# Values in five padded units, router logits through column groups, and a new order of the work

**Trace summary.** One profiled execution on the slowest core, in us unless ns is written; L12 is line 12 of the kernel. 1 busy time (PEld: TensorE's weight loads), 2 busy tenths in 40 slices (PEclk: granted clock), 3 DMA queues, 4 the chain that ended last, 5 costly groups with the idle time before them and its releaser, 6 DMA issues.

```text
span 584.8 us, 12112 instructions
## 1 busy us (share of the span) xinstructions
PE 540.2 (92%) x3636; PEld 443.5 (76%) x3636; DVE 403.5 (69%) x1290; ACT 370.2 (63%) x971; POOL 279.2 (48%) x287
## 2 busy tenths in 40 slices
PE   4899799999999995997999999999899899999997
PEld 2467778777886874887889788888799798886665
DVE  2485785998796996674488554667644569676997
ACT  1374797668875683964488999877586346442111
POOL 2000100755717337037675577767777766765000
PEclk9999899999999998899999999999999999999999
DMA  6226933547525519488765654677965998983773
GB/s 223 84 31 162 330 80 81 156 119 234 143 68 192 150 47 153 108 275 256 223 191 151 195 161 151 190 231 155 246 173 159 315 324 270 301 305 106 303 240 115
DMA packets 97975, 108.16 MB, mean 185 GB/s; under 512 B 42724, under 2 KB 85228, under 8 KB 97240
## 3 DMA queue, kind: packets, MB, share of 16 engines
q1 hardware_dynamic: 85624, 77.88, 46.7%
q0 software_dynamic: 12288, 29.51, 14.7%
HBM read 56.29 MB, written 48.55 MB: 179 GB/s over the span
## 4 chain that ended last, share of the span: by engine, by line
PE 60%; SPq 10%; ACT 9%; DMA 8%; DVE 5%; issue 4%; POOL 3%; another core or an unknown queue 2%; DVEq 0%; POOLq 0%; ACTq 0%
PE bank L1275 37%; PE bank L1497 7%; SPq L592 5%; PE bank L1449 4%; ACT soft L774 4%; PE bank L1351 4%; PE bank L1471 3%; DMA x_in<-in_x 3%; POOL ys L1248 3%; SPq L581 2%; PE bank L1339 2%; DMA ys<-x_res 2%; DMA soft<-ys 1%; DVE st L896 1%
## 5 line engine op out<-in xcount | busy, mean ns | idle before, releaser
L1248 POOL DMA_INDIRECT ys<-y_sb,early x144 | 145.1, 1007 | 65.7 <-issue 38.7
L1238 POOL DMA_INDIRECT xs<-xrow,slot x112 | 111.3, 993 | 98.3 <-DVE slot L1065 66.4
L774 ACT ACTIVATE soft<-soft,nmx 128x77 f32<-128x77 f32 x512 | 132.7, 353 | 17.6 <-DVE nmx L945 17.4
L1275 PE MATMUL bank<-v_blk,soft 128*128 128x136 f32 x640 | 82.4, 286 | 4.5 <-DMA v_blk<-v_scr 3.2
L1275 PEld LDWEIGHTS bank<-v_blk,soft 128*128 128x128 f32 x640 | 79.0, 195 | 8.3 <-issue 4.4
L1275 PE MATMUL bank<-x_t,w_up 128*128 128x128 f32 x576 | 75.0, 277 | 2.6 <-DVE w_up L1155 2.6
L1275 PEld LDWEIGHTS bank<-x_t,w_up 128*128 128x128 f32 x576 | 71.8, 192 | 5.6 <-issue 3.9
L1497 PE MATMUL bank<-w_ffn,hid 128*128 x288 | 74.1, 387 | 1.0 <-issue 0.6
L1230 POOL TENSOR_TENSOR rstd<-ve,neg_half 128x2 f32<-128x2 f32 (+1 forms) x24 | 20.2, 844 | 93.4 <-DVE ve L903 93.2
L936 DVE SCALAR_TENSOR_TENSOR soft<-bank,am_b 128x308 f32<-128x308 f32 x128 | 54.6, 469 | 8.7 <-PE bank L1339 4.3
L1155 DVE COPY w_up<-w_ffn 128x256 f32 x144 | 39.3, 316 | 30.7 <-PE bank L1275 21.6
(11 more groups left out here) (113 smaller groups left out, 807.4 us busy)
## 6 DMA issues: line engine op xcount, KB each, us to landing
early<-xs SPq DMA_DIRECT2D x144, 129.0 KB, 2.6
soft<-ys SPq DMA_DIRECT2D x28, 640.0 KB, 6.5
xrow<-xrow SPq DMA_DIRECT2D x28, 384.0 KB, 4.0
xs<-in_pad SPq DMA_DIRECT2D x34, 129.0 KB
x_in<-in_x SPq DMA_DIRECT2D x8, 512.0 KB, 4.3
w_ffn<-in_wffn SPq DMA_DIRECT2D x1, 4096.0 KB, 13.7
ys<-x_res SPq DMA_DIRECT2D x7, 512.0 KB, 4.5
out_rows<-xn SPq DMA_DIRECT2D x28, 128.0 KB
```

Of the source, the lines that this page charges most:

```text
L774: last = nc.scalar.activation(s, s, ACT.Exp, bias=nmx[:, r, HPC * c + h:HPC * c + h + 1])
L1238: nc.gpsimd.indirect_dma_start(xs[s][:, :], bass.IndirectOffsetOnAxis(ap=slot[:, n % 2, t, k:k + 1], axis=0), xrow[:, n % 2, t, k, :], Non ...
L1248: nc.gpsimd.indirect_dma_start(ys[s][:, :], bass.IndirectOffsetOnAxis(ap=xg[:, q % XG, b, E:E + 1].bitcast(U32), axis=0), y_sb[:, q % YR, ...
L1275: mm = nc.tensor.matmul(dst, lhs, rhs, start=k == 0, stop=k == len(pairs) - 1)
```

**Timings so far.**

| what | value |
|---|---|
| time, median of 3 (lowest to highest) | 595.84 us (591.95 to 596.55) |
| time of the profiled execution | 586.62 us |
| its span | 584.8 us |
| TensorE matmul (PE) busy | 540.2 us, 92% |
| TensorE weight load (PEld) busy | 443.5 us, 76% |
| VectorE (DVE) busy | 403.5 us, 69% |
| ScalarE (ACT) busy | 370.2 us, 63% |
| GpSimd (POOL) busy | 279.2 us, 48% |
| share of the closing chain: PE, SP's queue, ACT, DMA | 60%, 10%, 9%, 8% |

**Reference program.**

```python
# x (16, 256, 256), ctx (16, 77, 256), E = 256, 16 heads of 16, 2 shared and 16 routed experts of width 128, top 4
h = layernorm(x)
q, k, v = h @ Wq.T + bq, ctx @ Wk.T + bk, ctx @ Wv.T + bv       # split into 16 heads
probs = softmax(q @ k.T * D ** -0.5 + attn_mask (+ padding mask))  # 256 x 77 per head
x = x + tanh(g_xattn) * ((probs @ v) @ Wo.T + bo)
h = layernorm(x)
shared = gelu(h @ shared_up) @ shared_down                       # 2 experts, all tokens
p = softmax(h @ router_w.T)                                      # 16 logits per token
gate = top 4 of p
routed = (gelu(h @ routed_up) * gate) @ routed_down              # 4 experts per token
x = x + tanh(g_ffn) * (shared + routed)
```

**Change tried.**

1. Values: before, 8 units, each of two batches of 77 rows (77 of 128 partitions). After, 5 units of up to 256 rows of the context, in chunks of 128 rows; the last unit has 128 and 80 rows. A unit is stored by two DMAs, one per chunk, into a scratch whose rows are 272 elements apart instead of packed. A batch may now need two units before its blocks can be loaded.
2. Router logits: before, the tokens are the stationary side (128x128) and the router's weights the moving one, 16 columns. After, the weights are stationary, padded from 16 to 32 columns, and the 128 tokens of a tile move; each of the four tiles writes its own 32 partitions of the bank. ScalarE then copies the 128x128 result to SBUF, TensorE transposes it, and VectorE goes on from there.
3. The numbers of all steps of all engines are new, so every order and the banks are new. The numbers of the sync engine were made with issue lengths measured on its queue.

```diff
@@ -72,7 +72,9 @@
 
 
 KW = [412, 410, 410]
-V_UNITS = B // BPG
+
+V_ROWS = 2 * P
+V_UNITS = -(-CTX // V_ROWS)
 VB = 2
 
 
...
 DUE = {
     "PE": {
-        "K": (708, 848, 1249, 1735, 4696, 9503,),
-        "V": (988, 1949, 2253, 2426, 2643, 2890, 3234, 3473,),
...
+        "K": (675, 815, 2070, 2284, 2424, 2564,),
+        "V": (955, 1290, 1551, 2778, 2995,),
...
     "SP": {
-        "XIN": (0, 1672, 4318, 9961, 14094, 17976, 24471, 26730,),
...
-        "KOUT": (1588, 3688, 10339,),
-        "VOUT": (1630, 2638, 3520, 3562, 4234, 4276, 4696, 5662,),
-        "KB": (1084, 1714, 2680, 4360, 6458, 6794, 10003, 10863, 13120, 14507, 17136, 18063, 22220, 22640, 27846,
-            29480,),
-        "VB": (3016, 3730, 5158, 5954, 8195, 9457, 11199, 13590, 14934, 17472, 18913, 24614, 25202, 28492, 32762,
-            34958,),
...
+        "XIN": (338, 3436, 6131, 10543, 14206, 16737, 23462, 27539,),
...
+        "KOUT": (1051, 6176, 8795,),
+        "VOUT": (1618, 2527, 2644, 7045, 7162,),
+        "KB": (1096, 1735, 4201, 5569, 7279, 7697, 9490, 11653, 13153, 14251, 17716, 18135, 24128, 24547, 29056,
+            30614,),
+        "VB": (2761, 3526, 4934, 6266, 8116, 9908, 11019, 13571, 14834, 17082, 19210, 22432, 25838, 26473, 31255,
+            34570,),
...
-         "X2": "ACT", "R": "DVE", "RK": "DVE", "U": "ACT", "W": "DVE", "DU": "ACT", "DW": "DVE", "TURN": "ACT", "UP": "ACT"}
+         "X2": "ACT", "R": "ACT", "RT": "DVE", "RK": "DVE", "U": "ACT", "W": "DVE", "DU": "ACT", "DW": "DVE", "TURN": "ACT", "UP": "ACT"}
 
 
...
-        v_scr = dram("v_scr", [V_UNITS, S, 2 * E])
+        v_scr = dram("v_scr", [CTX, E + D])
...
-        w_rt = sb("w_rt", [P, C * N_ROUTED])
+        w_rt = sb("w_rt", [P, C * RW])
...
+        lg_t = bv_b[:, 0:P]
...
+        def value_chunks(i):
+
+            return [(r0, min(P, CTX - r0), j) for j, r0 in enumerate(range(V_ROWS * i, min(V_ROWS * (i + 1), CTX), P))]
+
...
             def store_values(i):
                 wait_free(sp, ("V", (i,)))
-                sp.dma_start(v_scr[i], v_st[0:S, i % VB, :]).then_inc(v_stored[i % VB], 16)
+                for r0, n, j in value_chunks(i):
+                    sp.dma_start(v_scr[r0:r0 + n, 0:E], v_st[0:n, i % VB, j * E:(j + 1) * E]).then_inc(v_stored[i % VB], 16)
 
...
-                sp.wait_ge(v_stored[i % VB], 16 * (i // VB + 1))
-                v_b = v_scr[i][:, j * E:(j + 1) * E].rearrange("s (c d) -> s c d", c=C)
+                for i in range(b * S // V_ROWS, (b * S + S - 1) // V_ROWS + 1):
+                    sp.wait_ge(v_stored[i % VB], 32 * (i // VB + 1))
+                v_b = v_scr[b * S:(b + 1) * S, 0:E].rearrange("s (c d) -> s c d", c=C)
...
+            def take_logits(n):
+                u = ("R", (n,))
+                if n == 0:
+                    for i in range(V_UNITS):
+                        wait_free(act, ("V", (i,)))
+                wait_full(act, u)
+                nc.scalar.activation(lg_t[:, :], bank(u)[:, 0:P], ACT.Copy).then_inc(bank_free[BANK[u]], 1)
+
...
-                nc.vector.tensor_tensor(v_st[0:S, i % VB, :].rearrange("p (j n) -> p j n", j=2),
-                                        bank(u)[0:S, :].rearrange("p (j n) -> p j n", j=2),
-                                        bc_mid(bv_b[0:S, :], 2), ALU.add).then_inc(bank_free[BANK[u]], 1)
+                chunks = value_chunks(i)
+                if chunks[-1][1] == P:
+                    last = nc.vector.tensor_tensor(v_st[:, i % VB, :].rearrange("p (j n) -> p j n", j=2),
+                                                   bank(u)[:, :].rearrange("p (j n) -> p j n", j=2), bc_mid(bv_b[:, :], 2),
+                                                   ALU.add)
+                else:
+                    for r0, n, j in chunks:
+                        last = nc.vector.tensor_tensor(v_st[0:n, i % VB, j * E:(j + 1) * E],
+                                                       bank(u)[0:n, j * E:(j + 1) * E], bv_b[0:n, :], ALU.add)
+                last.then_inc(bank_free[BANK[u]], 1)
...
             def shift_logits(n):
-                u = ("R", (n,))
-                lg = bank(u)[:, 0:TILES * N_ROUTED].rearrange("p (t n) -> p t n", t=TILES)
+                u = ("RT", (n,))
+                lg = bank(u)[:, 0:P].rearrange("p (t n) -> p t n", t=TILES)[:, :, 0:N_ROUTED]
...
-                for j in range(2):
-                    b = 2 * i + j
-                    mm = whole(bank(u)[0:S, j * E:(j + 1) * E],
-                               [(ctx_t[:, c, b * S:(b + 1) * S], w_half(w_kv, 1, c, 0, E)) for c in range(C)])
+                for r0, n, j in value_chunks(i):
+                    mm = whole(bank(u)[0:n, j * E:(j + 1) * E],
+                               [(ctx_t[:, c, r0:r0 + n], w_half(w_kv, 1, c, 0, E)) for c in range(C)])
                 mm.then_inc(bank_full[BANK[u]], 1)
...
-                for t in range(TILES):
-                    mm = whole(bank(u)[:, t * N_ROUTED:(t + 1) * N_ROUTED],
-                               [(x2_t[:, c, t * P:(t + 1) * P], w_rt[:, c * N_ROUTED:(c + 1) * N_ROUTED])
-                                for c in range(C)])
+                for c in range(C):
+                    for t in range(TILES):
+                        mm = nc.tensor.matmul(bank(u)[RW * t:RW * t + RW, 0:P], w_rt[:, RW * c:RW * c + RW],
+                                              x2_t[:, c, t * P:(t + 1) * P], start=c == 0, stop=c == C - 1)
                 mm.then_inc(bank_full[BANK[u]], 1)
+
+            def transpose_logits(n):
+                u = ("RT", (n,))
+                refill(u)
+                wait_free(pe, ("R", (n,)))
+                nc.tensor.transpose(bank(u)[:, 0:P], lg_t[:, :], ident[:, :]).then_inc(bank_full[BANK[u]], 1)
 
...
-        "wr": by_half(L0_ffn_router_w),
+        "wr": by_half(np.concatenate([np.asarray(L0_ffn_router_w), np.zeros((RW - N_ROUTED, E), np.float32)])),
```

More of the change, by code:

```diff
@@ L90 @@
 TABLE_STEPS = 18
+RW = P // TILES
 DUE = {
     "PE": {
[42 rows of a table removed]
-        "TURN": (23453, 23563, 24620, 24664, 24895, 25265, 25401, 26054, 26098, 26516, 26560, 26784, 27605, 28005,
[9 rows of a table removed]
-        "DOWN": (24090, 24708, 25031, 25170, 25537, 25867, 26142, 26421, 27174, 27649, 27818, 28464, 28677, 29283,
[4 rows of a table removed]
[43 rows of a table added]
+        "TURN": (23528, 23645, 24016, 24152, 25637, 25776, 25912, 26143, 26448, 26584, 27002, 27046, 27542, 27722,
[9 rows of a table added]
+        "DOWN": (24240, 24505, 25542, 25681, 26048, 26187, 26628, 26723, 27090, 27355, 28005, 28100, 28423, 28698,
[4 rows of a table added]
@@ L154 @@
     },
     "ACT": {
[L156 to L161, removed]
[15 rows of a table removed]
-        "REXP": (7688, 11600, 15248, 19225, 23199, 31086, 36551, 47001,),
@@ L178 @@
-        "U": (7946, 8134, 12036, 12224, 15582, 15770, 19559, 19838, 23331, 23604, 31319, 31507, 37254, 38309, 47414,
-            47581,),
-        "DU": (49843, 51440, 51708, 52055, 52402, 52923, 53096, 53443, 53964, 54137, 54658, 54831, 55178, 55525,
-            55959, 56219,),
-        "TURN": (23664, 23777, 24692, 24749, 24967, 25337, 25473, 26126, 26183, 26588, 26645, 26856, 27677, 28176,
[9 rows of a table removed]
-        "DOWN": (24383, 25154, 25660, 26265, 27467, 28457, 29438, 30084, 31234, 32128, 32680, 34436, 35392, 36082,
-            36869, 37409, 38603, 38977, 40465, 41435, 41978, 42620, 42990, 43364, 44319, 44961, 45596, 45970, 46690,
-            47720, 48311, 48681, 49225, 50257, 50713, 51267,),
+        "K": (843, 983, 2425, 2485, 7208, 7755,),
@@ new lines @@
+        "XT": (1535, 1593, 4479, 4537, 7815, 7873, 11674, 11732, 15353, 15559, 18845, 19131, 24672, 24730, 33009,
+            33305,),
+        "Q": (1925, 2098, 4861, 5129, 8405, 8678, 12069, 12678, 16084, 16302, 19584, 20057, 25169, 25342, 33574,
+            33931,),
+        "EXP": (2545, 2881, 3145, 3500, 3708, 4063, 4271, 4595, 6056, 6264, 6704, 6912, 7931, 8139, 8470, 8799, 9210,
[16 rows of a table added]
+        "REXP": (7516, 11526, 15411, 18903, 23658, 29938, 37026, 43001,),
+        "U": (7268, 7456, 11320, 11790, 15105, 15293, 19189, 19433, 22629, 22931, 30251, 30439, 38251, 38311, 43431,
+            43552,),
@@ new lines @@
+        "DU": (46558, 48274, 50639, 51412, 51672, 52019, 52540, 52713, 53060, 53494, 53754, 54188, 54448, 54795,
+            55316, 55489,),
+        "TURN": (23825, 23882, 24252, 24367, 25750, 25848, 25984, 26256, 26520, 26656, 27074, 27131, 27754, 27979,
[9 rows of a table added]
+        "DOWN": (24533, 25665, 26171, 26751, 28076, 28161, 28546, 29126, 30014, 32544, 33123, 33419, 34912, 35769,
+            36176, 37046, 38110, 38471, 40252, 41346, 42022, 42440, 42916, 43742, 44547, 45145, 45607, 46025, 46867,
+            47552, 47965, 48910, 49542, 50048, 50422, 50965,),
@@ L195 @@
     },
     "DVE": {
[3 rows of a table removed]
-        "MASK": (1267, 4578, 7364, 12148, 16114, 18842, 22722, 30207,),
```

(109 more changed lines are left out.)

**After the run.** New time over old: 0.952, so faster.

The changed kernel takes 567.29 us (562.18 to 571.07, 4 runs) against 593.89 us before (591.09 to 596.55, 4 runs). The medians differ by 26.6 us, or 4.5%. The slowest of the four executions after, the profiled one, ran at a lower granted clock (0.977) than the others (0.986 to 0.988) and is left out of the ratio, which is 0.952, 95% interval 0.943 to 0.962: 4.8% or 28 us faster. The prediction was 585 us, with 576 as its lower end.

The account below looks back on a forecast made before the run. TensorE, busy 92% of the span, was taken to bound the kernel, except in the first hundred microseconds. Gains of 7 (logits), 1 (values) and 3 us (order) sum to 11 us, from 595.8 to 585 us, range 576 to 596.

Parts of the forecast that it names:

- the logits: Router logits on TensorE's path: overlapping column groups cut a unit plus transpose from 1.7 to about 0.8 us, gaining 7 us.
- the values: Values, where the queue leads: 24 of 88 matmuls fewer, about 7 us of TensorE at most, counted as 1 us.
- the worth of the order: Sync engine's queue, early: true issue lengths bring x and blocks in time for some of roughly 24 us; counted 3 us.
- the copy and the second wait: ScalarE's copy and the second wait in the new logits: off the path, since other units fill TensorE.
- The way to the other side: Slower case: column groups run serially, transposes add 1 us, new order starves TensorE 6 us; about 603 us, chance 0.10.

**Why the prediction had the sign and missed the size.**

The prediction forecast 585 us, 11 us faster: 7 us from the logits, 1 from the values, 3 from the new order of the work. Measured were 567.3 us, 26.6 us faster by the medians and 4.8% by the ratio. **The main cause is the order of the steps.** With the old values and logits in the new order, the kernel took 573.3 us against 590.6 (ratio 0.971, interval 0.966 to 0.976): 17.3 us of gain, with all the old work still done. The rest, from 0.971 to 0.952, comes from the new values and logits together, and only inside the new order: put into the old one by fixed shifts of its step numbers, they took 594.9 us, 1% more than the kernel without them. Added in the other sequence, the forms first, the order is worth more still, from 1.010 to 0.952.

**The step that failed: the worth of the order, counted as 3 us.** It was sized from the one stretch where SP's queue led the closing chain, 24 to 53 us, as if an order could gain only what the queue holds there. Two runs that cut both tables at 200 us show the rest. The new order up to 200 us and the old one behind it took 584.4 us, 6.1 less than the 590.5 of the kernel before; the old order up to 200 us and the new one behind it took 578.6 us, 11.8 less by the medians. By the ratios the gains are 1.3 and 1.6%, and add up to the 2.9% of the whole. So about half or more lies where TensorE's busy share looked full. A share of 92% still left 44.6 us idle; the new order with the old work has 32.6 us (571.4 - 538.8) in its profile, of a span that is 13.4 us shorter. All but 1.4 us of that difference is idle time of TensorE.

Where it was idle is read from the windows: per stretch its length, then busy us of TensorE's matmuls, its weight loads, VectorE, ScalarE and GpSimd, the granted clock, and DMA. First the kernel before, then the old work in the new order:

```profile
0.00:40.00 40.00, 28.07 (x147) 17.15 (x148) 20.60 (x54) 14.96 (x44) 4.73 (x9) 1.00 0.43 122
...
160.00:230.00 70.00, 64.23 (x468) 50.47 (x468) 57.85 (x215) 47.18 (x137) 33.92 (x35) 1.00 0.48 110
230.00:300.00 70.00, 62.13 (x430) 53.88 (x430) 43.25 (x153) 43.46 (x116) 35.16 (x36) 0.93 0.75 227
...
400.00:500.00 100.00, 94.14 (x657) 84.39 (x656) 61.10 (x193) 59.40 (x141) 72.22 (x73) 0.98 0.81 241
```

```profile
0.00:40.00 40.00, 31.37 (x180) 19.78 (x181) 20.64 (x49) 17.16 (x52) 3.71 (x8) 1.00 0.49 141
...
160.00:230.00 70.00, 64.01 (x457) 50.48 (x456) 54.25 (x207) 46.11 (x132) 34.74 (x37) 0.97 0.53 115
230.00:300.00 70.00, 67.82 (x471) 58.71 (x471) 45.41 (x162) 52.38 (x134) 31.43 (x32) 0.98 0.72 214
...
400.00:500.00 100.00, 96.87 (x655) 86.37 (x654) 60.69 (x188) 56.68 (x129) 74.07 (x74) 1.00 0.91 270
```

The new order puts 3.3 us more of matmuls into the first 40 us, where the queue feeds the first attention; 5.7 us more between 230 and 300 us; and 2.7 us more between 400 and 500 us; up to 500 us no other stretch differs by over 1 us. The middle one is the change from attention to routed blocks. There the kernel before stands still on TensorE for 7.2 us at 227 us, and the new order with the old work for 3.8 us at 225.9 us.

**A gap may be paid twice.** The granted clock falls to its lower level, 1.2 instead of 2.4 GHz, at or shortly behind gaps of TensorE: in the profile before for 6.8 us from 230.9 us, which is inside the gap of 7.2 us and on behind it, where the window above has 0.93; for 3.4 us from 275.3 us, behind a gap of 3.2 us at 272.4. In the profile of the old work in the new order it falls for 3.4 us at 65.7, 195.4 and 229.5 us; the first and the last stand behind gaps of 1.3 and 3.8 us, the second behind none of over 0.8 us. The mean granted clock is 0.981 in 28 runs of the kernel before, 0.991 in the 6 of the new order with the old work, and 0.971 in the 12 of the new work in the old order, with 44.6, 32.6 and 57.1 us of idle time in their profiles. It does not follow the idle time strictly: the changed kernel has 0.984 with 38.1 us, the new order up to 200 us alone 0.989 with 42.7 us. One minus the clock, times the span, is 11.0, 5.1 and 17.3 us; it is what the lower level would cost if TensorE were busy all through it. By this estimate 5.9 of the order's 17.3 us are cost of the lower level that it avoids. Part of the lower level lies in gaps, where it costs nothing: in the two profiles TensorE's matmuls are busy for 13.4 and 10.0 us of it, which at half the speed is 6.7 and 5.0 us, only 1.7 us apart. So the estimate is 2 to 6 us, and the greater part of the 17.3 us is idle time itself. That the gaps bring the low level about was not tested by a run of its own.

**The step that held, and what it left out: the logits.** The prediction took four column groups to overlap as the four row groups of the scores do, and a unit with its transpose to need 0.8 us instead of 1.70. It needs 0.68 us, so 8.2 us for eight groups where 7 were counted. But it called the copy and the second wait off the path, and that did not hold in every order. In the old order, with the new steps shifted in, the new values and logits cut TensorE's busy time from 540.2 to 534.1 us and raised its idle time from 44.6 to 57.1 us. With the old logits put back alone into the changed kernel the ratio to before is 0.962 (0.956 to 0.967) against 0.952 (0.943 to 0.962) with the new ones: a gain of about 0.9%, or 5.5 us, which these intervals do not settle.

**The values.** Their row with the keys fell from 26.5 to 20.5 us of TensorE and VectorE's part from 5.4 to 3.6 us; the prediction's at most 7 us was fair. How much of it counts is known only as a difference of two runs, 0.971 with old values and logits and 0.962 with old logits alone, whose intervals overlap. The padding of the scratch was not taken apart.

**The way to the other side did not happen.** It had the column groups one after another, which the 0.57 us for 16 matmuls rules out, and a new order that starves TensorE for 6 us. The new order did the reverse; TensorE was starved, by 12.5 us of idle time more, where the new work stood in the old order.

**What stays open.** Whether the queue's measured issue lengths made the order better is not shown. In the old table the third load of x stands at 43.2 us and was issued at 53.1, in the new one at 61.3 and was issued at 72.8, so the new table is no nearer to the queue there. SP's new list alone with the other engines' old ones, and the reverse, were not tried. And what makes the new work lose in the old order is open: with TensorE's step that counts rows 3.4 us later its waits for the router's picks (7.3 us) went away, but the kernel took 603.7 us against the 593.8 of the kernel before. In its profile GpSimd waited 90.0 us for the slots of its scatters instead of 73.6, the routed blocks began 10.6 us later, and TensorE waited 7.0 us in one place for the rows of a block. Which of the new steps costs the time, or whether another placement of them in the old order would lose nothing, was not tried.

**What to carry to other kernels.**

Before pricing a change by the work that it removes, separate the order from the work: run the old work in the new order and the new work in the old order. Here those two gave -17 and +4 us, where the removed work had looked like the main term. In a kernel whose engines follow fixed lists, what an order can bring is judged by the idle time of the busiest engine over the whole span (here 44.6 us at 92% busy) and by its time at a lower clock, not by the share of the queue in one stretch. And a form that is cheaper on the busiest engine but longer from input to result may cost time until the steps around it are placed anew.

**What the runs showed of the hardware.**

- The first of the stores that pad the routed lists are slow. Each of these stores is 129 KB and moves as 16 packets of 8256 bytes; in the trace before they are issued from 218.4 us on. The 15 packets of this size that start between 219 and 223 us take 2.6 to 5.5 us each, 3.7 in the median, where away from this stretch the median of the size is 0.4 us. In the same four microseconds the 37 packets of 4128 bytes, from the scatters of rows, have a median of 0.19 us, though a few are slow too, up to 3.7 us. The changed kernel has the same, up to 5.5 us at 211 to 218 us and up to 5.7 us at 395 to 402 us. From 220 to 224 us the DMAs of the kernel before move 38 GB/s, against a mean of 185. Why the first ones are slow is not shown.
- While these stores are issued, engines are released late. In the trace before, the four matmuls of L1378 end by 226.1 us and ScalarE's copy of their bank, which waits for nothing else, starts at 233.43. The profile puts its 7.80 us down to "remote". The same wait is 7.3 us in the new work with the old order and 4.8 us (another copy) in the new order with the old work. With only the part behind 200 us in the new order the first padding packets are as slow, up to 6.1 us, but the longest such wait near them is 2.8 us. Why a release should be late is not shown.
- Sixteen matmuls with 128 moving columns in four column groups hold TensorE 0.57 us; sixteen with 154 columns in four row groups, 0.74 us; sixteen with 16 moving columns and a full weight load each, 1.70 us. In the last the number of columns does not set the pace: a matmul starts every 0.11 us there, and so do the transposes, which move 128 columns with a full weight load each. In the trace before, the weight loads of the old logits are busy 14.9 us and their matmuls 15.0.
